# A state-space layer's scaled residual add: two GpSimd operations in place of one VectorE operation

## The diff under test

VectorE's `add_output`, one scalar_tensor_tensor for each sequence of a group, goes. GpSimd does a multiplication of `acc` by the broadcast factor, in place, and an addition to `X`, each with 128x512 elements, with one new semaphore between them. They stand in GpSimd's order behind the sum of squares of a later sequence.

```diff
+                def scale_output(g, b):
+                    pool.wait_ge(s_part, (2 * g + 1) * B + b + 1)
+                    pool.wait_ge(s_rms, g * B + b + 1)
+                    nc.gpsimd.tensor_tensor(acc[:, b, :], acc[:, b, :], rms[:, b:b + 1].to_broadcast([P, D]),
+                                            ALU.mult).then_inc(s_scaled, 1)
+                def add_output(g, b):
+                    pool.wait_ge(s_scaled, g * B + b + 1)
+                    nc.gpsimd.tensor_tensor(X[:, b, :], X[:, b, :], acc[:, b, :], ALU.add).then_inc(s_added, 1)
...
                         sum_squares(g, 1, b)
                         if b >= 2:
                             root_mean_square(g, b - 2)
+                        if b >= 3:
+                            scale_output(g, b - 3)
+                        if b >= 4:
+                            add_output(g, b - 4)
                     root_mean_square(g, B - 2)
+                    scale_output(g, B - 3)
+                    add_output(g, B - 4)
                     root_mean_square(g, B - 1)
+                    for b in (B - 2, B - 1):
+                        scale_output(g, b)
+                        add_output(g, b - 1)
+                    add_output(g, B - 1)
...
-                def add_output(g, b):
-                    dve.wait_ge(s_part, (2 * g + 1) * B + b + 1)
-                    dve.wait_ge(s_rms, g * B + b + 1)
-                    nc.vector.scalar_tensor_tensor(out=X[:, b, :], in0=acc[:, b, :], scalar=rms[:, b:b + 1],
-                                                   in1=X[:, b, :], op0=ALU.mult, op1=ALU.add).then_inc(s_added, 1)
...
-                        if hf == 1 and b >= 3:
-                            add_output(g, b - 3)
-                        if hf == 0 and b < 3 and not first_of_all:
-                            add_output(g - 1, B - 3 + b)
...
                 take_squares(G - 1, B - 1)
-                for b in (B - 3, B - 2, B - 1):
-                    add_output(G - 1, b)
```

More of the change, by code:

```diff
@@ L1414, in mamba_layer @@
                  "s", "neg", "exp", "mix", "hdt", "y", "yadd", "yg", "sq", "pair", "fold", "quad", "sum", "msq", "rms", "yhi",
-                 "ylo", "out", "part", "added", "skip")
+                 "ylo", "out", "part", "added", "skip", "scaled")
         (s_const, s_pad, s_wT, s_whi, s_wlo, s_x, s_px, s_c0, s_c, s_act, s_hT, s_hid, s_cb, s_cbm, s_gx, s_gate,
          s_s, s_neg, s_exp, s_mix, s_hdt, s_y, s_yadd, s_yg, s_sq, s_pair, s_fold, s_quad, s_sum, s_msq, s_rms, s_yhi,
-         s_ylo, s_out, s_part, s_added, s_skip) = (sem("mb_s" + n) for n in names)
+         s_ylo, s_out, s_part, s_added, s_skip, s_scaled) = (sem("mb_s" + n) for n in names)
         def groups(eng, group):
```

## The computation

```python
yg = y * jax.nn.silu(gate)
ygr = yg.reshape(b, s, G_M, gsz)
ygr = ygr * jax.lax.rsqrt(jnp.mean(ygr * ygr, axis=-1, keepdims=True) + EPS)
y = ygr.reshape(b, s, D_INNER) * gnorm_w
out = jnp.einsum('bsd,od->bso', y, out_proj_w)
return residual + out
```

## Baseline

| | before |
|---|---|
| median of 3 runs, us | 3557.89 (3557.09 to 3561.04) |
| profiled execution, us | 3556.57 |
| its span, us | 3554.7 |
| TensorE busy | 3265.5 us (92%) |
| VectorE busy | 2466.6 us (69%), 4192 instructions |
| ScalarE busy | 1949.4 us (55%) |
| GpSimd busy | 747.8 us (21%), 804 instructions |

### One profiled run, no edit

The page is one execution under the profiler, slowest core; times in us unless marked ns, Lnnn a source line. Parts: engine busy times, 40 slices in busy tenths (PEclk is TensorE's granted clock), DMA queues, the critical chain, the costliest instruction groups (busy, mean ns, idle before and its releaser), DMA issues. The chain is left out here.

```text
span 3554.7 us, 59523 instructions
## 1 busy us (share of the span) xinstructions
PE 3265.5 (92%) x20076; PEld 2747.8 (77%) x20076; DVE 2466.6 (69%) x4192; ACT 1949.4 (55%) x4074; POOL 747.8 (21%) x804
## 2 busy tenths in 40 slices
PE   5799999999999999999789999994799799999995
PEld 4688878888787887888678888883577588888884
DVE  5677777777776777777667777777566466666665
ACT  5476767767676776767544444442366344444441
POOL 3111121111112111111223322322111022222221
PEclk9899999999999999999899999996899799999998
DMA  2211111011111101111110110000100010000101
GB/s 68 63 39 38 39 36 37 25 43 39 39 39 34 39 25 43 39 38 39 45 56 31 38 41 30 30 13 7 49 1 0 32 49 31 31 31 30 42 1 45
DMA packets 112300, 123.97 MB, mean 35 GB/s; under 512 B 10261, under 2 KB 68010, under 8 KB 111994
## 3 DMA queue, kind: packets, MB, share of 16 engines
q1 hardware_dynamic: 111994, 120.04, 10.8%
HBM read 113.72 MB, written 6.29 MB: 34 GB/s over the span
## 5 line engine op out<-in xcount | busy, mean ns | idle before, releaser
L1972 DVE SCALAR_TENSOR_TENSOR mb_conv<-mb_padded,mb_conv_w,mb_conv 128x512 f32<-128x512 f32 x480 | 372.8, 779 | 99.1 <-ACT mb_conv L1811 62.0
L1543 POOL TENSOR_TENSOR mb_squares<-mb_squares 128x256 f32<-128x256 f32 x128 | 112.3, 877 | 1225.6 <-ACT mb_squares L1860 1225.6
L210 PE MATMUL mb_ps_x<-mb_h_hi,mb_wg_hi 128*128 128x256 f32 x1024 | 300.2, 293 | 7.1 <-ACT mb_gate L1841 7.1
L212 PE MATMUL mb_ps_x<-mb_h_hi,mb_wg_lo 128*128 128x256 f32 x1024 | 287.9, 281 | 0.0
L211 PE MATMUL mb_ps_x<-mb_h_lo,mb_wg_hi 128*128 128x256 f32 x1024 | 287.9, 281 | 0.0
L210 PE MATMUL mb_ps_x<-mb_h_hi,mb_wx_hi 128*128 128x512 f32 x640 | 266.8, 417 | 7.5 <-DVE mb_wx_lo L1960 6.4
L757 ACT ACTIVATE xa_probs<-xa_masked,xa_negmax 128x128 f32<-128x128 f32 x512 | 199.5, 391 | 115.5 <-DVE xa_negmax L878 115.5
L750 ACT ACTIVATE xa_o_hi<-xa_ps_o 128x512 fp32r<-128x512 f32 x128 | 76.9, 601 | 329.8 <-PE xa_ps_o L212 329.8
L212 PE MATMUL mb_ps_x<-mb_h_hi,mb_wx_lo 128*128 128x512 f32 x640 | 254.3, 397 | 0.0
L211 PE MATMUL mb_ps_x<-mb_h_lo,mb_wx_hi 128*128 128x512 f32 x640 | 252.4, 394 | 0.0
L210 PE MATMUL xa_ps_y<-xa_wo_hi,xa_o_hi 128*128 128x512 f32 x512 | 213.2, 416 | 2.8 <-DVE xa_o_lo L882 2.8
(11 more groups left out here) (372 smaller groups left out, 9436.6 us busy)
## 6 DMA issues: line engine op xcount, KB each, us to landing
mb_raw_x<-L_attn_in_proj_w SPq DMA_DIRECT2D x80, 256.0 KB, 2.7
mb_raw_g<-L_attn_in_proj_w SPq DMA_DIRECT2D x64, 256.0 KB, 2.7
mb_raw_o<-L_attn_out_proj_w SPq DMA_DIRECT2D x64, 256.0 KB, 3.0
xa_raw_a<-L_xattn_wq SPq DMA_DIRECT2D x8, 1024.0 KB
xa_raw_a<-L_xattn_wo SPq DMA_DIRECT2D x8, 1024.0 KB, 5.1
xa_raw_a<-L_xattn_Wq SPq DMA_DIRECT2D x8, 1024.0 KB
xa_raw_a<-L_xattn_Wo SPq DMA_DIRECT2D x8, 1024.0 KB, 5.2
mb_segment<-mb_sum_rows SPq DMA_DIRECT2D x256, 8.0 KB
```

Of the source, the lines that this page charges most:

```text
L210: nc.tensor.matmul(dst, a_hi, b_hi, start=first, stop=False)
L212: return nc.tensor.matmul(dst, a_lo, b_hi, start=False, stop=last)
L1543: nc.gpsimd.tensor_tensor(squares[:, 0:2, :], squares[:, 0:2, :], squares[:, 2:4, :], ALU.add).then_inc(s_pair, 1)
L1972: nc.vector.scalar_tensor_tensor(out=conv[:, part, :], in0=padded[:, part, j:j + P], scalar=taps[j], in1=conv[:, part, :], op0=ALU.mult, o ...
```

## Measured

Run time went up by 0.56%.

| | before | after |
|---|---|---|
| median, us (5 runs each) | 3560.01 (3557.09 to 3563.51) | 3579.53 (3574.56 to 3584.23) |
| ratio, after to before | | 1.0056, 95% interval 1.0041 to 1.0071 |
| profiled execution, us | 3556.57 | 3584.23 |
| its span, us | 3554.7 | 3582.4 |

The account below looks back on a forecast made before the run. The prediction took TensorE as busy nearly throughout the state-space layer, with VectorE mattering at group ends. Loop delays of 6 us, late pairs 2 and the layer's end 5 made +13 us: 3571 us, range 3554 to 3592.

Parts of the forecast that it names:

- the 47.6 us spared on VectorE: State-space layer: 64 VectorE operations of 744 ns removed, mostly slack because TensorE is busy nearly throughout.
- take turns at SBUF: Both engines working from SBUF: a GpSimd operation holds up VectorE's next one for most of its length; 542 to 1481 ns.
- the pairs in the last three sequences of a group's loop: Each group's end: net delay 2.3 us at most, about 0.8 against the group's order, 6 us in 8 groups.
- 3.75 us of delay: Last three sequences of a group: 3 x 1.25 us, half of GpSimd's 2.5 us per sequence, before 1.5 us spared.
- the late pairs: Between groups: GpSimd's late pairs delay the next group's convolutions, an estimated 2 us in all.
- the end costs 5 us once: Layer's end: three additions, 2.07 us, become five GpSimd operations behind the last factor, 6.5 to 7.2 us; 5 us more.
- The way to the other side: Group ends: turns fall into VectorE's pauses, 1.5 us spared shortens TensorE's wait in seven groups, -10 us; with end's +5, 3553.

## Afterwards

### Why the prediction was right in the time and partly wrong in the place

The cause of the measured outcome, 19.5 us (1.0056): the last three sequences' multiplications and additions of each group, five operations of GpSimd behind the group's last factor, read SBUF while VectorE convolves for the next group from SBUF; in the group looked at, two sets of three convolutions grow from 2.32 and 2.54 us to 2.98 and 4.33, VectorE has no pause there, and TensorE waits. That made 14.0 us in the seven crossings between groups (a crossing is the stretch from a group's last sum of squares to the next group's first). In the trace the layer's end added 4.6 us, which the times of the experiments do not bear out; the remaining 1.6 us of the 20.2 by which the state-space layer grew in the trace lie ahead of any changed operation.

It is shown from three sides. With the five operations moved into the next group's loop the crossings took 448.4 us, as before (448.3; 462.4 in the changed kernel), and the time was that of before (1.0000, 0.9991 to 1.0010). The kernel before with five additions in that place that nothing waits for took about 12 us more (1.0034, 1.0023 to 1.0046). The kernel before with memsets there, GpSimd writing almost alone, took no more (0.9995, 0.9985 to 1.0004).

Point by point:

- That the 47.6 us spared on VectorE are mostly slack, since TensorE is busy nearly throughout: supported. With the first five sequences of each group alone on GpSimd, which takes 40 of the 64 operations off VectorE, the kernel could not be told from the one before (0.9992, 0.9982 to 1.0001).
- That the two engines take turns at SBUF, so that VectorE's operations grow: right. VectorE's busy time fell by 6.5 us, not 47.6, and its convolutions grew beside GpSimd's additions and not beside its memsets.
- That the pairs in the last three sequences of a group's loop delay TensorE by 0.8 us a group, 6 us in all: wrong. The sixteen loops over the eight sequences, two for each group, take 771.8 us in either kernel. The turns did happen; one multiplication by the gate took 1.83 us beside an addition that GpSimd had begun 0.01 us earlier, 0.69 us without. What the turns cost VectorE there was about what the spared additions gave it. In the group looked at the last two multiplications by the gate grew by 1.14 and 0.22 us, where the step had 3.75 us of delay, and two additions, 1.48 us, were gone. The step also had VectorE without a pause through the last three sequences; before the change it waits there for 0.38, 0.70 and 1.47 us. The last sequence's gated product ended 47.6 us behind the loop's first sum of squares in the changed kernel and 47.7 us before.

In the changed kernel these are the two rows, of VectorE's timeline and of GpSimd's:

```profile
920.18 1.83 DVE L2074 TENSOR_TENSOR mb_yg<-mb_yg,mb_gate 128x512 f32<-128x512 f32 x1
```

```profile
920.17 1.29 POOL L1569 TENSOR_TENSOR X<-X,mb_acc 128x512 f32<-128x512 f32 x1
```

- That the late pairs cost the next group's convolutions 2 us in all: the mechanism was right, the size was not. It was 14.0 us, 2.0 a group. The 2 us were put down without a row, and the step did not ask whether VectorE has a pause there. In the timeline before it has none between 934.85 and 954.74 us, while GpSimd's five operations come in one piece of nearly 8 us, with nothing spared on VectorE beside them.
- That the end costs 5 us once, before a barrier: 4.6 us in the trace, so right there. The five operations took 5.7 us and not 6.5 to 7.2, since a multiplication took 1.04 us and was priced as an addition. The times do not bear the cost out: with the five operations moved and the end left as it is, it should have shown as 4.5 us, which lies outside the interval.
- The way to the other side, turns that fall into pauses and a shorter wait of TensorE for VectorE's `take_squares`: the loops did take the turns up, but the wait stayed, 13.1 us against 13.2 in five groups.

So the sum of 13 us and the time of 3571 came near to 3579.53, and the range of 3554 to 3592 held it, with a term of 6 us that didn't exist and one of 2 us that was 14. That the two errors partly offset each other, 6 us too much and 12 too little, is luck; the direction rests on the turns at SBUF, which the sum had right.

What stays open: the five additions without a reader cost 10.0 us in the crossings, the real ones 14.0. The convolutions beside them were longer in the changed kernel (4.33 against 3.82 us), but what makes that difference was not tried. And the end's 4.6 us are seen in the traces alone: with the five operations moved and the end left as it is, the medians differ by 0.4 us, with an interval of -3.2 to +3.6 us, and nothing in that trace shows where the time comes back. What of the 19.5 us the end made is therefore not shown; the crossings' 14.0 are.

### What to carry to other kernels

Work that goes from VectorE to GpSimd still meets VectorE wherever both read from SBUF: ask of every stretch into which it falls whether VectorE has a pause there, not only of the stretch that it leaves. TensorE's share does not answer that: it was busy for 41.02 of 42.00 us in a loop (870 to 912 us) and for 27.28 of 28.00 in the crossing (930 to 958 us) before the change. The same kind of operations cost nothing in the loop, where VectorE has pauses and is spared work, and 2 us a group in the crossing, where it has neither. At the beginning of the same crossing a set of convolutions grew by 0.55 us ahead of a pause of 2.96 us; with the late operations moved it still took 3.09 us, and the crossings were as short as before. Where the data may come later, putting them behind that stretch took the cost away here. Operations that stand in a row behind a late value (here the last factor) are the ones to look at, since they come in one piece.

### What the runs showed of the hardware that was not expected

GpSimd's multiplication of 128x512 by a factor broadcast along the row took 1.04 us where nothing stood in its way, its addition of two such tiles 1.26 us. And the length that a shared operation gains goes to either side: GpSimd's own addition had a median of 1.73 us in the layer. The time that an operation of VectorE stands waiting is counted as its own busy time (0.69 us became 1.83), so VectorE's busy share, 69% before and after, does not show that 64 operations left it.
